# First feed-forward layer moved into the attention steps, with four PSUM banks in rotation

**Profile.** The page is one execution under the profiler, slowest core; times in us unless marked ns, Lnnn a source line. Parts: engine busy times, 40 slices in busy tenths (PEclk is TensorE's granted clock), DMA queues, the critical chain, the costliest instruction groups (busy, mean ns, idle before and its releaser), DMA issues. The chain is left out here.

```text
span 1090.4 us, 15279 instructions
## 1 busy us (share of the span) xinstructions
PE 962.9 (88%) x5522; PEld 659.4 (60%) x5522; DVE 572.2 (52%) x1371; ACT 432.6 (40%) x777; POOL 270.5 (25%) x394
## 2 busy tenths in 40 slices
PE   2788989988689888899998889898899999999885
PEld 2544454335554443478887655444488888878783
DVE  3645555433355656455454636757453645444468
ACT  1355554442326554433333244654522423222340
POOL 7311212334425451311021023521200101010044
PEclk9989999787769999999999989989999999999997
DMA  5000000000010111000000020110000000000001
GB/s 142 4 2 13 1 15 2 13 8 10 1 63 8 33 33 32 1 22 1 1 1 1 1 73 21 39 40 15 19 1 1 1 1 1 1 1 1 1 1 39
DMA packets 27572, 18.09 MB, mean 17 GB/s; under 512 B 6221, under 2 KB 25770, under 8 KB 27370
## 3 DMA queue, kind: packets, MB, share of 16 engines
q1 hardware_dynamic: 27498, 17.12, 5.6%
HBM read 15.63 MB, written 1.05 MB: 15 GB/s over the span
## 5 line engine op out<-in xcount | busy, mean ns | idle before, releaser
L1118 DVE TENSOR_REDUCE mneg<-PS 128x2 f32<-128x308 f32 (+1 forms) x384 | 184.0, 517 | 161.6 <-PE PS L736 155.6
L1534 ACT ACTIVATE work<-PS 124x512 f32<-124x512 f32 (+1 forms) x272 | 160.4, 605 | 135.2 <-PE PS L819 134.4
L1266 DVE TENSOR_TENSOR work<-PS,work 128x512 f32<-128x512 f32 (+2 forms) x168 | 114.8, 685 | 175.5 <-PE PS L876 129.8
L1559 ACT ACTIVATE work<-PS 128x512 f32<-128x512 f32 (+2 forms) x168 | 100.1, 597 | 253.3 <-PE PS L876 240.9
L893 PEld LDWEIGHTS PS<-down_w,work 128*128 128x128 f32 (+2 forms) x1472 | 174.6, 193 | 6.2 <-DVE work L1266 1.3
L893 PE MATMUL PS<-down_w,work 128*128 128x128 f32 (+2 forms) x1472 | 174.8, 276 | 1.0 <-DVE work L1266 1.0
L874 PE MATMUL PS<-xh_sb,arena 128*128 128x512 f32 (+2 forms) x352 | 148.7, 422 | 10.4 <-DVE work L1266 9.6
L1629 POOL TENSOR_SCALAR rstd<-bn_mv 128x4 f32<-128x4 f32 x32 | 8.7, 271 | 537.7 <-DVE bn_mv L1038 537.6
L876 PE MATMUL PS<-xh_sb,arena 128*128 128x512 f32 (+2 forms) x352 | 141.7, 403 | 0.0
L875 PE MATMUL PS<-xl_sb,arena 128*128 128x512 f32 (+2 forms) x352 | 141.0, 400 | 0.0
L736 PE MATMUL PS<-kb_sb,qxt_sb 97*128 97x308 f32 x256 | 88.6, 394 | 19.6 <-DVE mneg L1118 14.9
(11 more groups left out here) (169 smaller groups left out, 1209.7 us busy)
## 6 DMA issues: line engine op xcount, KB each, us to landing
ctx_rep<-in_ctxT SPq DMA_DIRECT2D x12, 308.0 KB, 3.2
stage<-in_w SPq DMA_DIRECT2D x8, 256.0 KB, 3.6
stage<-in_wg SPq DMA_DIRECT2D x8, 176.0 KB, 2.4
stage<-in_wu SPq DMA_DIRECT2D x8, 176.0 KB, 2.9
x_res<-in_x SPq DMA_DIRECT2D x4, 256.0 KB, 4.0
down_w<-in_w SPq DMA_DIRECT2D x1, 1024.0 KB
down_w<-in_wd SPq DMA_DIRECT2D x8, 128.0 KB
out<-x_res SPq DMA_DIRECT2D x4, 256.0 KB, 2.3
```

The source lines that it names most:

```text
L1118: dve.tensor_reduce(mneg[:, a % 2, t, h0:h0 + 2], PS[:, mx_bank(i_main, m), 0:2 * (KT0 if layer == 0 else KC)].rearrange("p (h n) -> p h n ...
L1266: dve.tensor_tensor(HH[0:rows, e % 2, j, :], PS[0:rows, 2 * (n % 2) + 1, :], SS[0:rows, n % 2, :], ALU.mult).then_inc(*sig["h"].mark((i, n)))
L1534: act.activation(P[0:rows, n % P_RING, :], PS[0:rows, n % 2, :], ACT.Exp, scale=SCALE).then_inc(*sig["p"].mark((i, n)))
L1559: act.activation(SS[0:rows, n % 2, :], PS[0:rows, bank, :], ACT.Silu).then_inc(*sig["act"].mark((i, n)))
```

**Starting point.**

| what | value |
|---|---|
| median of three runs | 1090.92 us |
| the profiled execution | 1092.3 us, span 1090.4 us |
| TensorE busy | 962.9 us (88%) |
| VectorE busy | 572.2 us (52%) |
| ScalarE busy | 432.6 us (40%) |
| GpSimd busy | 270.5 us (25%) |
| mean granted TensorE clock | 0.939 |

**Task.**

```
x = x + L0_attention(layernorm(x), ctx, mask)      # 154 + 64 keys
x = x + L0_ffn(layernorm(x)):
    lt = x[:, 1:17]; even, odd = lt[:, ::2], lt[:, 1::2]
    m1 = (even[:, :4, :, None] * odd[:, :4, None, :]).reshape(B, 512, 128)
    m2 = (even[:, 4:, :, None] * odd[:, 4:, None, :]).reshape(B, 128, 512)
    h = gelu(x @ W1.T + scale * (x @ m1.T) + b1)
    out = h @ W2.T + scale * (h @ m2.T) + b2
x = x + L1_attention(layernorm(x), ctx)            # 154 keys, q and k with RMS norm
x = x + L1_ffn(...)                                # 4 experts of 512, gated
x = x + L2_attention(...); x = x + L2_ffn(...)     # rotary; 8 experts of 352 and a shared one
x = x + L3_attention(...); x = x + L3_ffn(...)
```

**Modification.** F0 is no longer a stage of its own. Its layer norm, its weight products, its four up tiles with the GELU, its four down tiles and its addition to x are pieces put at steps of the attention items 1 to 5: those of batch b begin at step 9 of attention item b + 1 and end in the item after it, and the layer norm and the query projection of attention item 4 + b follow there. The hidden values, the changed weights and the rows for them get buffers of their own. In an attention item every use of banks 2 to 5 takes the one of the four that was taken longest ago, in place of a fixed bank; in other items banks 4 and 5 rotate so. The maxima of the next item are spread over two more steps. The layer norm's two buffers alternate in the new order of use. The diff, cut to its core:

```diff
+MAIN = [i for i, item in enumerate(ITEMS) if item[0] != "F0"]
...
+def norm_order():
+    shared = [j for b in range(B - 1) for j in (B + 1 + b, 2 * B + b)]
+    return list(range(B + 1)) + shared + list(range(3 * B - 1, len(ITEMS)))
+NORMS = norm_order()
+def ring(j):
+    return NORMS.index(j) % 2
...
+def spill(a, n):
+    while a < 3 * B - 1 and n >= n_slots(item_of(a)) + 4:
+        n -= n_slots(item_of(a)) + 4
+        a += 1
+    return a, n
+def attention_plan(i):
     slots = {}
+    layer, b = ITEMS[i][1:]
+    a = layer * B + b
+    N = n_slots(i)
     def put(n, *piece):
         slots.setdefault(n, []).append(piece)
+    def put_later(first, n, *piece):
+        a_, n_ = spill(first, n)
+        if a_ == a:
+            put(n_, *piece)
+    nxt, nxt2 = after(i, 1), after(i, 2)
+    if a == 1:
+        put(20, "bv", 1)
+    shared = B <= a + 2 < 2 * B
+    if is_attn(nxt2) and not shared or is_ffn(nxt2):
+        for t in range(T):
+            put(t, "ln", nxt2, t)
+        put(3, "norm", nxt2)
+    if is_attn(nxt):
+        a1 = a + 1
+        if a in (0, 2 * B):
+            put(0, "kt", a1)
+        for h in range(HL):
+            put(h // 2, "kb", a1, h)
+        for g in range(G):
+            put((2, 3, 5, 6)[g], "qxt", a1, g)
+        first = 5
+        for m in range(N_MAX):
+            put(first + m * (N + 1 - first) // N_MAX, "max", a1, m)
+        put(first + 1 + (N_MAX - MT_LAST) * (N + 1 - first) // N_MAX, "mt", a1, 0)
+        put(N + 1, "mt", a1, 1)
+        put(N, "v", a1, 0)
+        put(N + 1, "v", a1, 1)
+    if is_attn(nxt2):
+        put(N + 3, "kt", a + 2)
+    if is_ffn(nxt):
+        put(2, "xt", nxt)
+        put(3, "after_xt", nxt)
+        for n in range(3):
+            put(5 + n, "late", nxt, n)
+    if is_attn(after(i, -1)):
+        put(6, "finish", after(i, -1))
+    for b0 in range(B):
+        j = B + b0
+        for t in range(T):
+            put_later(b0 + 1, 9, "ln", j, t)
+        put_later(b0 + 1, 10, "norm", j)
+        put_later(b0 + 1, 13, "rows", j)
+        put_later(b0 + 1, 16, "xt", j)
+        put_later(b0 + 1, 17, "after_xt", j)
+        put_later(b0 + 1, 20, "late", j, 0)
+        for n in range(4):
+            put_later(b0 + 1, n_slots(item_of(b0 + 1)) + (b0 == 3) + n // 2, "up0", j, n)
+        for t in range(T):
+            put_later(b0 + 2, 1 + t, "down0", j, t)
+        put_later(b0 + 2, 4, "acc0", j)
+        n = B + b0
+        for t in range(T):
+            put_later(b0 + 2, 4, "ln", item_of(n), t)
+        put_later(b0 + 2, 5, "norm", item_of(n))
+        for x, name in ((9, "xt"), (11, "q"), (11, "q1"), (16, "q2"), (16, "q3"), (20, "q4"), (21, "qsplit"), (22, "qlow")):
+            put_later(b0 + 2, x, name, item_of(n) if name == "xt" else n)
+    if is_attn(nxt2) and not shared:
+        put(7, "xt", nxt2)
+        put(9, "q", a + 2)
+        for n, name in ((9, "q1"), (11, "q2"), (12, "q3"), (16, "q4"), (17, "qsplit"), (18, "qlow")):
+            put(n, name, a + 2)
+    if a + 2 < 3 * B:
+        put(10, "kproj", a + 2)
+        for n, name in ((10, "k1"), (15 if shared else 12, "k2"), (16 if shared else 13, "k3"), (N if shared else N - 2, "ksplit"), (N + 1 if shared else N - 1, "klow")):
+            put(n, name, a + 2)
+    if layer > 0:
+        n_w = len(weight_chunks(layer))
+        for c in range(b * n_w // B, (b + 1) * n_w // B):
+            put(4 + 3 * (c - b * n_w // B), "w", layer, c)
+    return slots
...
-        W1E = arena[:, 7168:7168 + 2048].rearrange("p (r h n) -> p r h n", r=2, h=2)
+        W1E = arena[:, 8192:8192 + 2048].rearrange("p (r h n) -> p r h n", r=2, h=2)
...
+        bank_of, taken_at, held = {}, {}, set()
+        def shared_banks(i_main):
+            if i_main is None:
+                return tuple(range(8))
+            return (2, 3, 4, 5) if ITEMS[i_main][0] == "A" else (4, 5)
+        def take_bank(i_main, label, pair=False):
+            pool = tuple(n for n in shared_banks(i_main) if n not in held)
+            if pair:
+                firsts = [n for n in pool if n % 2 == 0 and n + 1 in pool]
+                bank = min(firsts, key=lambda n: max(taken_at.get(n, -1), taken_at.get(n + 1, -1)))
+            else:
+                bank = min(pool, key=lambda n: taken_at.get(n, -1))
+            for n in (bank, bank + 1) if pair else (bank,):
+                taken_at[n] = len(bank_of)
+            bank_of[label] = bank
+            return bank
...
-        def mx_bank(i_main, m):
-            if i_main is None:
-                return (0, 1, 2, 3, 6, 7)[m % 6]
...
-                bank = mx_bank(i_main, m)
+                bank = take_bank(i_main, ("mx", a, m))
...
-                if bank in taken:
-                    pe.wait_ge(*taken[bank])
+                wait_for(bank)
...
+            def up0(i_main, i, n):
+                b, bank = ITEMS[i][2], take_bank(i_main, ("up0", i, n))
+                if n == 0:
+                    pe.wait_ge(*sig["xl"].at(i))
+                    pe.wait_ge(*sig["lora_l"].at(i))
+                wait_for(bank)
+                cols = slice(n * 128, (n + 1) * 128)
+                pe.matmul(PS[:, bank, :], W1E[:, b % 2, 0, cols], xH[:, i % 2, :], start=True, stop=False)
+                pe.matmul(PS[:, bank, :], W1E[:, b % 2, 0, cols], xL[:, i % 2, :], start=False, stop=False)
+                pe.matmul(PS[:, bank, :], W1E[:, b % 2, 1, cols], xH[:, i % 2, :], start=False, stop=True).then_inc(*sig["up"].mark((i, n, 0)))
+                taken[bank] = sig["h_gelu"].at((i, n))
+            def down0(i_main, i, t):
+                b = ITEMS[i][2]
+                if t == 0:
+                    pe.wait_ge(*sig["h_gelu"].at((i, 3)))
+                    pe.wait_ge(*sig["lora_w"].at((i, 1)))
+                    wait_for(take_bank(i_main, ("y0", i)))
+                    held.add(bank_of["y0", i])
+                bank = bank_of["y0", i]
+                for j in range(4):
+                    mm = pe.matmul(PS[:, bank, t * 128:(t + 1) * 128], HH0[:, j, t * 128:(t + 1) * 128], W2E[:, b % 2, j * 128:(j + 1) * 128],
+                                   start=(j == 0), stop=(j == 3))
+                if t == T - 1:
+                    mm.then_inc(*sig["y"].mark((i, 0)))
+                    taken[bank] = sig["resid"].at(i)
+                    held.remove(bank)
+                    taken_at[bank] = len(bank_of)
...
-            def attention_out(i):
+            def attention_out(i_main, i):
                 _, layer, b = ITEMS[i]
                 pe.wait_ge(*sig["on"].at(i))
-                pe.wait_ge(*taken[5])
+                bank = take_bank(i_main, ("o", i))
+                wait_for(bank)
                 for t in range(T):
-                    mm = pe.matmul(PS[:, 5, t * D:(t + 1) * D], ON[:, t * 128:(t + 1) * 128], WA[:, layer % 2, 3, :],
+                    mm = pe.matmul(PS[:, bank, t * D:(t + 1) * D], ON[:, t * 128:(t + 1) * 128], WA[:, layer % 2, 3, :],
...
+            def accumulate0(i):
+                b = ITEMS[i][2]
+                dve.wait_ge(*sig["y"].at((i, 0)))
+                dve.wait_ge(*sig["bias_in_x"].at(i))
+                xb = x[:, b * T:(b + 1) * T, :]
+                dve.tensor_tensor(xb, PS[:, bank_of["y0", i], :].rearrange("p (t n) -> p t n", t=T), xb, ALU.add).then_inc(*sig["resid"].mark(i))
...
+            def gelu(i, n):
+                act.wait_ge(*sig["up"].at((i, n, 0)))
+                if n == 0:
+                    act.wait_ge(*sig["w_ffn0_in"].at(0))
+                    if ITEMS[i][2] > 0:
+                        act.wait_ge(*sig["y"].at((i - 1, 0)))
+                act.activation(HH0[:, n, :], PS[:, bank_of["up0", i, n], :], ACT.Gelu, bias=b1T[:, n:n + 1]).then_inc(*sig["h_gelu"].mark((i, n)))
```

More of the change, by code:

```diff
@@ L65, with after, ring_before @@
 ITEMS = [(kind, n // 2, b) for n, kind in enumerate(KINDS) for b in range(B)]
+MAIN = [i for i, item in enumerate(ITEMS) if item[0] != "F0"]
+def after(i, n):
+    p = MAIN.index(i) + n
+    return MAIN[p] if 0 <= p < len(MAIN) else None
 def is_attn(i):
-    return 0 <= i < len(ITEMS) and ITEMS[i][0] == "A"
+    return i is not None and ITEMS[i][0] == "A"
 def is_ffn(i):
-    return 0 <= i < len(ITEMS) and ITEMS[i][0] != "A"
+    return i is not None and ITEMS[i][0] != "A"
+def norm_order():
[4 more added lines that the diff above has]
+    return NORMS.index(j) % 2
+def ring_before(j):
+    n = NORMS.index(j)
+    return NORMS[n - 2] if n >= 2 else None
 def item_of(a):
@@ L113, in carries_on, with put @@
 def carries_on(i):
-    return ITEMS[i][0] in ("F0", "F1", "F2") and i + 1 < len(ITEMS) and ITEMS[i + 1][0] == ITEMS[i][0]
+    return ITEMS[i][0] in ("F1", "F2") and after(i, 1) is not None and ITEMS[after(i, 1)][0] == ITEMS[i][0]
+def spill(a, n):
[4 more added lines that the diff above has]
+def attention_plan(i):
+    slots = {}
+    layer, b = ITEMS[i][1:]
+    a = layer * B + b
+    N = n_slots(i)
+    def put(n, *piece):
+        slots.setdefault(n, []).append(piece)
```

(107 more changed lines are left out.)

259 lines of the change are left out of this document (123 added, 136 removed).

**Outcome.** New time over old: 0.9502, so faster.

The changed kernel takes 1035.88 us, the median of four runs (1033.84 to 1040.36), against 1090.86 us before: a ratio of 0.9502, 95% interval 0.9469 to 0.9536, so 55 us less. The profiled execution took 1035.18 us. One statement in the description of the change above is wrong: the maxima have the steps that they had, since 5 + m x (N + 1 - 5) // 32 is 5 + m x (N - 4) // 32. What did move in every attention item are the query transposes of the next item, from steps 1, 2, 3, 4 to 2, 3, 5, 6, and the key copies on ScalarE, from one a step to two.

What follows compares the result with a forecast made beforehand. TensorE was taken to bound the kernel. From 1090.9 us, 29 us went for the vanished stage and 8 us for the rotation, and 7 us came back for table loads and chains: 1061 us, range 1043 to 1079.

Steps and rivals of the forecast that it cites:

- the sum's silence on placement: The forecast sum 1090.9 - 29 - 8 + 7 = 1061 us had no term for the steps at which pieces stand.
- The rotation: Attention items: four banks in rotation shorten TensorE's waits for maxima and query transposes; 8 us gained over nine items.
- The move: F0's matmuls go into attention items, where VectorE and ScalarE have room: 29 us less, against 7 us of costs.
- the vanished stage: End of attention 0 to first score of attention 1: 94.00 us at clock 0.75 becomes 65.2 at 0.90, 29 us less.
- table loads and chains: Attention items: table switches cost TensorE perhaps 5 us, successive layer norm, query and key chains 2 us; 7 us added.
- The loads: GELU batches among attention items: seven more table loads, 9 us of ScalarE, perhaps 5 us reaching TensorE at item boundaries.
- The strongest way to the other side: In-order queues meet the long chain late; five items stall 8 us or more, clock drops: 1096 us; chance of slower 0.07.

**Why the prediction was right in direction and too small in size.**

The forecast was 1061 us, within 1043 to 1079, and the kernel took 1035.88 us, below the range. The direction held: 55 us less, ratio 0.9502 (0.9469 to 0.9536), where 30 us were forecast. The step that failed is the sum's silence on placement: the new steps of the pieces stood in it at nothing and brought 19.9 us. The rotation stood in it at 8 us and brought 12.7 us, by another way than the one priced. Together they make up nearly all of the 25 us by which the forecast was too small.

The main cause, by runs that put the parts in one after the other: the first feed-forward layer moved into the attention steps with fixed pairs of banks takes 1068.48 us, 22.4 us less than before; four banks in rotation on top of that bring 1055.80 us, 12.7 us more; the places of the query transposes (steps 2, 3, 5, 6 instead of 1 to 4), the down tiles ahead of them, and the key copies two a step bring 1035.88 us, another 19.9 us. The three depend on each other. With the new steps but without the rotation the kernel takes 1103.26 us, more than before. The region from the end of the first item of attention 0 to the end of attention 1, with the same 1663 matmuls, shows what each part changed in TensorE's time:

| kernel | region | TensorE busy | idle |
|---|---|---|---|
| before | 353.6 us | 308.9 us | 44.7 us |
| moved, fixed pairs | 336.1 us | 301.8 us | 34.4 us |
| moved, rotation | 321.8 us | 284.6 us | 37.2 us |
| changed, with the new steps | 302.4 us | 279.8 us | 22.6 us |

The move took idle time and busy time, the rotation busy time alone, the new steps mostly idle time.

The move. Forecast were 29 us for the vanished stage less 7 us for table loads and chains, 22 us net; measured were 22.4 us. That agreement is in part luck, since the parts behind the net were not measured apart and do not all stand. The loads were priced at 5 us, and with exponentials in place of the GELUs the kernel took 1034.40 us, 1.5 us less, within the spread of the runs; the stretch that holds the GELUs was 304.9 us, not shorter than 302.4. Seven more loads were forecast and the trace has six, 25 against 19. ScalarE still loads a table four times for the GELUs and four times for the way back, 1283 ns each in the trace, but hardly any of it reaches TensorE. The Trainium skill, page "ScalarE: Activation LUTs", section "What ACT_TABLE_LOAD costs", states the same 1283 ns and about 1380 ns of drain besides for every switch to a different set; an estimate from it for eight switches is 21 us of ScalarE. The trace agrees on the load.

The vanished stage. It was priced by scaling TensorE's busy time there, 71.76 us, with the clock, as if all of it were work. Part of it was pace: with the 32 maxima of the next layer put back in a row behind the item, the kernel takes 18.3 us more, and in the row TensorE is shown busy 10.98 of 11.00 us at a clock of 0.50 while VectorE, without a break, sets the speed at 12.41 / 32 = 0.39 us each. How much of the 18.3 us is pace and how much lower clock was not separated. Over the whole region the busy time fell by 29.1 us. The 192 matmuls for maxima account for 10.9 us of it (71.4 to 60.4); the mean clock, 0.92 against 0.89, for an estimated 10 us (308.9 x (1 - 0.89 / 0.92)), in part the same ones. The rest was not split; matmuls that stand close enough to overlap would give such a fall. The Trainium skill, page "TensorE: Matmul & The Clock Gate", states in section "Back-to-back issue gap" an isolated gap of N / 2.4 + 2.5 ns between matmuls at 2.4 GHz and, under "Single matmul latency", (398 + N) / 2.4 ns for one bf16 matmul alone; for 512 columns that is an estimated 216 and 379 ns. The trace is near both: in the changed kernel such matmuls in a row, at a clock of 1.00, are shown 0.39 us long and start 0.23 us apart, so that part of each lies under its neighbour.

The rotation. It was priced at half of the visible waits for maxima and transposes, 8 us. Put alone into the kernel before it brings 17.0 us (1072.26 against 1089.24 us), and behind the move 12.7 us. But the waits are not where the gain lies. With the rotation alone the waits for maxima fell from 20.9 to 5.8 us, yet query transposes then waited 35.6 us for the copies of the keys, since in turn they get a bank that ScalarE still reads, and TensorE's idle time went from 127.4 to 129.9 us. The gain is busy time, 962.9 to 942.4 us for the same matmuls at no higher clock, and 20.4 us of these 20.5 are the 384 matmuls for maxima (137.5 to 117.1 us): this fits a TensorE that with two banks is held at VectorE's pace, with part of that hold shown as busy. Behind the move it is the same: the same 384 fall from 137.3 to 117.7 us, and idle time in the region rises by 2.8 us.

The placement. This term was missing from the sum, and it is the step that failed: 19.9 us of the 55 come from where pieces stand. The diff showed it, and it was read as a side matter; the text on the change even names the wrong piece, the maxima, as spread. The main mechanism is the turn in the rotation. With the transposes early and the down tiles late, a down tile that follows two transposes gets a bank of the key transposes and waits for ScalarE's copies, 8.5 us in four waits (6.2 in three and 2.3 in one), and in two items without a down tile, where the key copies are one a step, a transpose waits 3.5 and 2.8 us likewise. With the new steps no down tile waits, and all waits for the copies of the keys come to 2.6 us in place of 14.8. Put back one at a time the transposes cost 4.6 us and the down tiles 5.4 us in total time, together with the key copies 19.9 us. With the early transposes alone they wait 11.5 us for the key copies; with the late down tiles alone no down tile waits and the waits for the key copies stay at 2.6 us, so how those 5.4 us arise is open. The key copies were never changed alone.

The strongest way to the other side, in which in-order queues meet the long chain late, five items stand still for 8 us each and the gain is eaten at 1096 us, did not come: the longest wait for the chain's operands in the region is 4.6 us, once, for the keys' low parts from GpSimd. The kernel with the new steps and fixed pairs of banks took 1103.26 us, but not in this way. Its down tiles waited 15.4 us for a bank, and still its region was 6.9 us shorter than before; it lost 12.9 us in attention 2, where nothing of the moved layer stands, with TensorE's clock at 0.83 against 0.95.

**What to carry to other kernels.**

When pieces of a stage are spread into another, the order in which they ask for shared buffers is part of the change and needs a term of its own: walk the rotation at the new steps and look for a piece that gets the buffer of a slow reader. Take a busy share for work only where no other engine sets the pace; where TensorE and VectorE alternate one by one, price the stage by the slower of them and expect much of that pace to vanish once other work stands between. And do not price a wider ring by the waits that the narrow one shows: here the gain came out of TensorE's busy time, and the ring brought new waits that only the new steps removed.

**What the runs showed of the hardware that was not expected.**

TensorE can be shown busy for a whole stretch at its lower clock, 10.98 of 11.00 us at 0.50, while its 28 matmuls of 308 columns are only fed at the pace of VectorE, 0.39 us each; their mean length is then 584 ns in the trace. The same 384 matmuls are shown 137.5 us busy with two banks behind them and 117.1 us with four, at a mean clock of 0.94 and 0.93. Eight changes of ScalarE's table, seen at 1283 ns each, made no difference to the total that could be told from the spread of the runs, and none to the region in which they stand.
